# Bias attention: both remaining groups of the preceding pair's weighted sums in the first step, and the jobs dealt anew over the steps

## The edit

The two groups of sums left over from the preceding pair (its third and fourth) are both computed in step 0, one right behind the other; before, the fourth was computed in step 1. VectorE copies both out after both are done. The waits of the second group on the ring and on its PSUM half fall away. Of the jobs, OUT and job 4 move from step 3 to step 1, behind job 2, so that step 3 keeps job 3 alone; job 1 stays in step 0, and step 4 keeps its three. `EXPS_FIRST` and the chunks stay as they are.

```diff
-OLD_SUMS_AT = {0: 2, 1: 3}
+OLD_SUMS = (2, 3)
...
-JOBS_AT = [(1,), (2,), (), (OUT, 3, 4), (0, 5, OUT + 1)]
+JOBS_AT = [(1,), (2, 4, OUT), (), (3,), (0, 5, OUT + 1)]
 EXPS_FIRST = [2, 1, 3, 2, 0]
...
             def o_evac(i, par, o):
-                dve.wait_ge(pv_done, i * 4 + (o + 1))
+                dve.wait_ge(pv_done, i * 4 + (len(DUOS) if o in OLD_SUMS else o + 1))
...
-                    elif s in OLD_SUMS_AT and not first:
-                        o_evac(i - 1, 1 - par, OLD_SUMS_AT[s])
+                    elif s == 0 and not first:
+                        for o in OLD_SUMS:
+                            o_evac(i - 1, 1 - par, o)
...
                 pe.wait_ge(dve_out, done(True))
-                pe.wait_ge(o_out, i * 4 + o)
+                if o == OLD_SUMS[0]:
+                    pe.wait_ge(o_out, i * 4 + o)
                 weighted(par, o)
...
-                    elif s in OLD_SUMS_AT and not first:
-                        old_product(i - 1, 1 - par, OLD_SUMS_AT[s], lambda vector: before(i, vector))
+                    elif s == 0 and not first:
+                        for o in OLD_SUMS:
+                            old_product(i - 1, 1 - par, o, lambda vector: before(i, vector))
```

## The program it belongs to

```python
def _L0_attn_b_ref(x, Wq, Wk, Wv, Wo, bo, rel_pos_bias):
    q = (x @ Wq).reshape(B, T, H, dh).transpose(0, 2, 1, 3)
    ...
    logits = jnp.einsum('bhqd,bhkd->bhqk', q, k)
    logits = logits + causal[None, None] + _pos_bias(rel_pos_bias, T)[None]
    logits = logits / dh
    probs = jax.nn.softmax(logits, axis=-1)
    out = jnp.einsum('bhqk,bhkd->bhqd', probs, v)
    out = out.transpose(0, 2, 1, 3).reshape(B, T, H * dh)
    return out @ Wo + bo
...
x = x + _L0_attn_b_ref(_layernorm(x, axis=-1), L0_attn_b_Wq, ...)
```

## Baseline

| what | value |
|---|---|
| median of 3 runs | 1814.77 us |
| profiled execution | 1812.8 us, span 1811.0 us, granted clock 0.984 |
| TensorE (PE) busy | 1730.9 us, 96% |
| VectorE (DVE) busy | 1220.2 us, 67% |
| ScalarE (ACT) busy | 1103.6 us, 61% |
| GpSimd (POOL) busy | 637.2 us, 35% |

### One profiled run, no edit

One profiled execution on the slowest core, in us unless ns is written; L12 is line 12 of the kernel. 1 busy time (PEld: TensorE's weight loads), 2 busy tenths in 40 slices (PEclk: granted clock), 3 DMA queues, 4 the chain that ended last, 5 costly groups with the idle time before them and its releaser, 6 DMA issues.

```text
span 1811.0 us, 35612 instructions
## 1 busy us (share of the span) xinstructions
PE 1730.9 (96%) x12121; PEld 962.6 (53%) x12121; DVE 1220.2 (67%) x2981; ACT 1103.6 (61%) x2591; POOL 637.2 (35%) x983
## 2 busy tenths in 40 slices
PE   6799999999989899999999999999999999999898
PEld 3333333333336566666666666666666666666555
DVE  6888888888737566666666666666666666666654
ACT  5448888888863465665665665656566565566422
POOL 7613322332246333333333333333333333333311
PEclk9779999999999999999999999999999999999999
DMA  4501111111111100000000000000000000000011
GB/s 127 161 2 47 40 35 44 47 40 33 28 39 47 40 11 13 24 13 12 25 13 12 25 13 13 24 13 13 24 13 13 24 13 13 24 13 12 20 41 42
DMA packets 57153, 54.64 MB, mean 30 GB/s; under 512 B 7570, under 2 KB 50354, under 8 KB 56982
## 3 DMA queue, kind: packets, MB, share of 16 engines
q1 hardware_dynamic: 56566, 51.18, 9.9%
q10 hardware_dynamic: 416, 1.25, 0.2%
HBM read 36.84 MB, written 11.56 MB: 27 GB/s over the span
## 4 chain that ended last, share of the span: by engine, by line
PE 72%; ACT 14%; issue 6%; POOL 4%; DVE 4%; DMA 0%; DVEq 0%; POOLq 0%
PE ps L1728 13%; PE ps L1719 12%; PE ps L1756 10%; ACT room L1564 8%; PE ps L832 7%; PE ps L1697 5%; PE ps L794 4%; PE ps L816 4%; PE ps L1708 3%; PE ps L1701 3%; ACT probs L696 2%; PE ps L792 2%; PE ps L1263 1%; PE ps L1270 1%; PE ps L1274 1%
## 5 line engine op out<-in xcount | busy, mean ns | idle before, releaser
L1530 POOL TENSOR_SCALAR room<-room,b_rden 128x256 f32<-128x256 f32 (+7 forms) x512 | 376.5, 749 | 720.1 <-DVE b_rden L1618 720.1
L1564 ACT ACTIVATE room<-room,b_neg_max 128x256 f32<-128x256 f32 (+7 forms) x512 | 394.0, 772 | 247.0 <-DVE b_neg_max L1611 247.0
L1611 DVE CUSTOM_DVE_ANT_0 room<-ps,band 128x256 f32<-128x256 f32 (+7 forms) x512 | 359.8, 754 | 151.6 <-PE ps L1719 106.3
L734 DVE TENSOR_REDUCE row_max<-ps 128x1 f32<-128x512 f32 (+2 forms) x576 | 357.2, 682 | 47.9 <-PE ps L794 45.4
L696 ACT ACTIVATE probs<-ps 128x512 f32<-128x512 f32 (+3 forms) x768 | 316.9, 507 | 54.1 <-PE ps L816 46.3
L1728 PE MATMUL ps<-identf,room 128*128 128x128 f32 x2304 | 316.0, 280 | 11.7 <-ACT pair_qk L1554 2.1
L1728 PEld LDWEIGHTS ps<-identf,room 128*128 128x128 f32 x2304 | 252.8, 141 | 108.9 <-issue 56.6
L1719 PE MATMUL ps<-pair_qk 64*128 64x512 f32 (+3 forms) x1536 | 292.9, 507 | 2.8 <-DVE b_neg_max L1611 2.8
L1628 DVE COPY probsT<-ps 128x256 f32<-128x256 f32 (+2 forms) x256 | 137.0, 540 | 106.1 <-PE ps L1728 106.1
L794 PE MATMUL ps<-stack 64*128 64x128 bf16 (+2 forms) x1280 | 178.7, 274 | 8.3 <-issue 6.8
L1719 PEld LDWEIGHTS ps<-pair_qk 64*128 64x128 f32 x1536 | 130.3, 187 | 101.1 <-issue 87.8
(11 more groups left out here) (176 smaller groups left out, 1945.7 us busy)
## 6 DMA issues: line engine op xcount, KB each, us to landing
band<-bias_rows_dram SPq DMA_DIRECT2D x64, 128.0 KB, 2.1
stack<-qk_parts_dram SPq DMA_DIRECT2D x64, 96.0 KB
qk_parts_dram<-room SPq DMA_DIRECT2D x6, 768.0 KB, 5.1
stack<-qk_parts_dram SPq DMA_DIRECT2D x64, 64.0 KB
bias_rows_dram<-bias_rows_once_dram SPq DMA_DIRECT2D x16, 192.0 KB, 3.8
w_pair<-L_attn_b_Wq SPq DMA_DIRECT2D x33, 64.0 KB, 1.9
w_pair<-L_attn_b_Wk SPq DMA_DIRECT2D x33, 64.0 KB, 2.0
w_pair<-L_attn_b_Wv SPq DMA_DIRECT2D x33, 64.0 KB, 2.0
```

The costliest lines, as they stand in the source:

```text
L734: dve.reduce_max(dst, src, AX.X).then_inc(p1_max, 1)
L1530: pool.tensor_scalar(p, p, rden[:, slot, k, h:h + 1], 1.0, ALU.mult, ALU.mult).then_inc(norm_done, 1)
L1564: act.activation(p, p, ACT.Exp, bias=mneg[:, slot, k, h:h + 1], scale=-1.0, accum_out=den[:, slot, k, h:h + 1]).then_inc(exp_done, 1)
L1611: dve.tensor_tensor_reduce(out=sc[slot][:, h, lo:lo + w], in0=psS[h][:, lo:lo + w], in1=band[par][:, h, T - w:T], scale=1.0, scalar=-LOW, ...
```

## Expected

TensorE was taken to bound all five steps of a pair; 0.7 us lost less 0.3 us won gave 0.4 us a pair, times 31 about 12 us, a little less for margins: 1824 us, 80% between 1806 and 1835.

## Measured

About level: a run takes 0.38% more time than it did.

The changed kernel takes 1820.84 us (median of 6 runs, 1818.83 to 1820.96) against 1813.65 us before (6 runs, 1812.37 to 1814.85). The ratio is 1.0038, with a 95% interval of 1.0028 to 1.0047: slower by 7.2 us.

What follows compares the result with a forecast made beforehand.

Steps and rivals of the forecast that it cites:

- The direction and the place: All five steps of a pair: TensorE bounds them, no work is added or removed; chance of slower 0.62, faster 0.25.
- the wait in step 3: Transposes of step 3: third chunk waits for job 3's bank behind two exponentials, about 0.9 us against 0.4, 0.5 us more.
- One start of a group less: Sums in step 0: two groups standing together pay the start cost once less, a gain of about 0.15 us a pair.
- Step 0: Transposes of step 0: ScalarE now copies job 1's bank out in time, a gain of 0.17 us (2.26 against 2.09).
- Step 1: First chunk of step 1: waits for job 2's bank behind one exponential, an estimated loss of 0.2 us.
- margins on ScalarE's side: Allowance on the whole: a little less than the 12 us loss, as ScalarE's margins are estimates; no size of its own.
- The rival: Step 3, first follow-up's alternative: transposes wait for GpSimd's normalised rows, so holding the exponential back leaves about 1821 us; no chance given.

## Review

### Why the prediction was right, and which of its terms were off

**The main cause.** The changed kernel is 7.2 us slower because step 3 of each pair was left with one job (a projection for the next pair, computed by TensorE and copied out by ScalarE). Jobs and chunks (groups of up to four transposes) share three PSUM banks in turn, so the third chunk of the step needs the bank of that job. ScalarE executes in order and copies the job out only behind two exponentials of 0.7 us. The transposes of that step take 2.91 us instead of 2.44. With the second exponential held back behind the chunks, and nothing else changed, they took 2.43 us and the kernel 1804.0 us instead of 1820.84. With the new dealing of jobs alone, the 2.91 us were there too and the kernel took 1829.72 us. The page of the Trainium skill "PSUM — Partial Sum Buffer", section "Engine vs sequencer instructions", says that the queues of ScalarE, VectorE and GpSimd are strictly first in, first out. The runs agree: the same copy started 0.70 us behind the transposes with two exponentials ahead of it and 0.20 us with one.

**The direction and the place were right.** The prediction said that TensorE bounds all five steps, that no work changes, and that the wait in step 3 for the bank of its one job outweighs the gains. It gave 0.5 us a pair for that wait: a loss of 0.9 us against 0.4 now. The difference measured is 0.47 us. Its two parts were both too small, as they were counted from the 2.09 us of step 1, which holds a delay itself: against sixteen transposes without a wait (1.91 us from their start to the next group) step 3 lost 0.53 us before and 1.00 us after.

**One start of a group less, right.** It said 0.15 us a pair from two groups of sums standing together: they take 4.04 us against 2.53 + 1.66, which is 0.15. The Trainium skill's page "TensorEngine Tiling (Array Packing)", section "Key Properties", says that a change of tiling mode drains TensorE. The trace agrees in sign: the two groups in one mode (128 rows by 64 columns) need 0.15 us less side by side than apart, between groups of other modes. No run separates the change of mode from the start of a group as such.

**Step 0 was sized too small.** The prediction expected that job 1, coming later in step 0, would be copied out by ScalarE in time, so that the transposes behind it no longer wait for its bank. That happened: before, the weights of their second half waited 0.33 us for ScalarE's copy, and after they wait for nothing. But it gave 0.17 us, the difference between 2.26 and 2.09 us, the busy times of sixteen transposes in step 0 and in step 1. The 2.09 us of step 1 held a delay too, so they were no floor: with the merge the transposes of step 0 took 1.91 us instead of 2.20, a gain of 0.29. This is the larger part of the miss.

**Step 1, nearly right.** It gave 0.2 us for the wait of the first chunk in step 1 for the bank of job 2, which ScalarE copies out behind one exponential. Measured were 0.14 us ahead of the transposes, which started at 1220.60 instead of about 1220.47 (the last job's start at 1219.61 and 0.86 us, its length in step 4), and 0.03 in them.

**The sum.** It said 0.7 lost and 0.3 won, 0.4 us a pair, about 12 us over 31 pairs. Measured were 0.64 lost (0.47 + 0.14 + 0.03) and 0.44 won (0.15 + 0.29), 0.20 us a pair in 30 pairs, and 7.2 us in all. The gains and losses are close to each other, so the error of 0.12 us in the one term of step 0 is 3.6 us, half of the result. The forecast of 1824 us is 9.2 us above the 1814.77 us then measured: nearly 3 us were taken off the sum for margins on ScalarE's side, with no term behind them. Those margins held (0.47 us of 0.5 in step 3); the sum was too high for step 0, so that the 3 us brought it closer to the 1820.84 us is luck.

**What it did not see.** The two halves of the change do not add: against the kernel before, the merged sums alone cost 27 us (1841.77 us), the jobs alone 15 us (1829.72 us), and together 7 us. The sums that left step 1 had covered waits there: without them the transposes of step 1 took 1.33 us more. One wait was for the bank of job 2, the other for the rows of the last, one-block tile, whose division on GpSimd comes behind four maxima on VectorE. It was the rows that ended the step: with job 2 copied out early the bank wait was gone, but the kernel took 1841.41 us and the step 6.24 us instead of 6.23, with 4.8 us of work for TensorE (scores 1.92, job 0.96, transposes 1.91). In the changed kernel the two jobs moved there, 1.75 us and a wait of 0.14 us, fill that hole, and take the cover from step 3 in turn.

**The rival.** A row of the profile puts the wait in step 3 down to GpSimd's rows and not to ScalarE's copy. That fell: the division that ends there kept its place (it starts 0.12 us behind the first transpose) when the wait shrank by 0.48 us, and it is for the last six of the sixteen transposes, while the wait comes after the fifth.

### What to carry to other kernels

Where one engine is busy throughout, a group of its work is also the cover for a chain on the others. Before moving it, add up for each step what is left against two ends: when the in-order engine can hand back the bank that the next group needs, and when the last input is ready. After a job is moved, look at what ScalarE does ahead of its copy: here one exponential put behind the chunks turned 7 us of loss into 10 us of gain (1804.0 us against 1814.38 for the kernel before), while the same edit in the kernel before, which had more jobs in that step, did nothing.

### What the runs showed that was not expected

The wait that a row names is not safe where two engines end together. With the new dealing of jobs alone, one and the same gap of 0.6 us in step 3 was put down to ScalarE in 16 pairs and to GpSimd in 13; in the changed kernel it was put down to GpSimd in all 29 pairs between 700 and 1700 us, and moving ScalarE's copy alone closed it. The row of the weight load named the right one in both (ScalarE, 0.84 us), but it is not safe either: with the sums merged and job 2 copied out early it named VectorE in 29 pairs, where GpSimd's rows were last. What settles it is what the program makes the group wait for, and when each of these was done.

The busy time of TensorE misled as well: it fell by 22.7 us while the kernel got slower. Most of that (17.7 us) is in a part that the change leaves alone and that took the same time, with 60 matmul records missing from the trace after; about 5 us are waits inside the modelled ends (2.50 us busy for sixteen transposes that are busy for 1.99 us without a wait).

Taking one wait away can show nothing where a second one ends later: step 1 with the merged sums alone took 6.23 us with a wait of 0.96 us for a bank in it, and 6.24 us without that wait, because the last tile's transposes started 5.90 us into the step both times.
